# Second norm: the transposes of three query tiles done in 32x32 blocks on VectorE

### What does this kernel compute?

```python
x = x + attention(layernorm(x), wq, bq, wk, bk, wv, bv)      # 32 query heads, 8 key heads, D = 128, rotary, no mask
x = x + ffn_lora(layernorm(x), kernel, gate, lora_A, ...)    # one 4096x4096 product plus a rank-64 term
# layernorm: (x - mean) / sqrt(var + 1e-5) over 4096 columns
```

### What was edited?

Chunks 0 to 11 (the three query tiles whose second norm runs inside the attention) are no longer transposed by TensorE. VectorE transposes `xn2` in 32x32 blocks, four instructions of 128x1024 per chunk, into `xb`, which lies in the first half of the chunk's own input buffer `x1c`. Sixteen VectorE copies per chunk, each of 32 partitions by 1024 elements, then carry the blocks from one partition quarter to another, into the old layout of `xn2T`. A chunk's list is 17 steps long instead of 13 and starts at step 20 instead of 24. The loads of later chunks into `x1c` wait for the copies instead of for the apply. Chunks 12 to 15 keep TensorE's transposes.

```diff
 def ln2_base(c):
-    return 24 + 13 * c
+    return 20 + 17 * c
...
+    xb = [at(f"xb{i}", [128, 4, EC, 32], BF16, SB + (96 + 16 * i) * K1) for i in range(2)]
...
 # TensorE, stage B
                     for c in range(4):
-                        for b in range(4):
-                            if s == ln2_base(c) + 9 + 2 * b:
-                                pe_ln2_transposes(t, 4 * (tt - 1) + c, b)
-                        if s == ln2_base(c) + 17:
+                        if s == ln2_base(c) + 18:
                             pe_ax(t, 4 * (tt - 1) + c)
-                        if s == ln2_base(c) + 20:
+                        if s == ln2_base(c) + 21:
                             pe_axturn(t, 4 * (tt - 1) + c)
...
+    def dve_turn2(v, cc, k):
+
+        v.wait_ge(s_p2, 4 * cc + max(k, 1) + 1)
+        v.transpose(xb[cc % 2][:, :, 8 * k:8 * k + 8, :].rearrange("p q m a -> p m q a"),
+                    xn2[:, 1024 * k:1024 * k + 1024].rearrange("p (m q b) -> p m q b", q=4, b=32)).then_inc(s_vt, 1)
+
+    def dve_move2(v, cc, k):
+
         tt, c = divmod(cc, 4)
+        i, q = divmod(k, 4)
+        if k == 0:
+            v.wait_ge(s_vt, 4 * cc + 4)
+            if tt >= 1:
+                v.wait_ge(s_f, ffn_last(tt - 1, c))
+        mv2 = v.tensor_copy(xn2T[32 * q:32 * q + 32, :, c * 128 + 32 * i:c * 128 + 32 * i + 32],
+                            xb[cc % 2][32 * i:32 * i + 32, q, :, :])
+        if q == 3:
+            mv2.then_inc(s_e2, 1)
...
 # VectorE, stage B
-                        if b + 7 <= step < b + 11:
-                            dve_apply2(v, cc, step - b - 7)
-                        for k in range(4):
-                            if step == b + 10 + 2 * k:
-                                dve_t2evict(v, cc, k)
+                        if step == b + 7:
+                            dve_apply2(v, cc, 0)
+                            dve_apply2(v, cc, 1)
+                        if step in (b + 8, b + 10, b + 12, b + 13):
+                            dve_turn2(v, cc, (8, 10, 12, 13).index(step - b))
+                        if step in (b + 9, b + 11):
+                            dve_apply2(v, cc, 2 + (step - b - 9) // 2)
+                        if b + 14 <= step < b + 18:
+                            for k in range(4):
+                                dve_move2(v, cc, 4 * (step - b - 14) + k)
...
 # SyncE, sp_x1load and sp_x1late
         if cc >= 2:
-            y.wait_ge(s_p2, 4 * (cc - 1))
+            y.wait_ge(s_e2, 4 * (cc - 1))
...
         if c < 2:
-            y.wait_ge(s_p2, 4 * (11 + c))
+            y.wait_ge(s_e2, 4 * (11 + c))
```

More of the change, by code:

```diff
@@ L176, in build_program, with ps2 @@
     pOs = pO[:].rearrange("p (b r) -> p b r", r=512)[:, :, 128:128 + VP + 1:VP]
-    def ps2(tt, b):
-        return pF[1][:].bitcast(BF16) if tt < 3 else st[1][:, 512 * (b % 2):512 * (b % 2) + 512].bitcast(BF16)
+    def ps2(b):
+        return st[1][:, 512 * (b % 2):512 * (b % 2) + 512].bitcast(BF16)
     def psA(cc):
@@ L234, in build_program @@
     s_t2, s_e2 = sem("t2p"), sem("t2e")
+    s_vt = sem("vt")
     s_ax, s_axs, s_at, s_axe = sem("ax"), sem("axs"), sem("at"), sem("axe")
@@ L497, in pe_ln2_transposes @@
     def pe_ln2_transposes(t, cc, b):
-        tt, c = divmod(cc, 4)
+        c = cc - 12
         t.wait_ge(s_p2, 4 * cc + b + 1)
[L501 to L507, removed]
+        t.wait_ge(s_e2, 4 * cc + b - (1 if c + b > 0 else 0))
         for k in range(8):
             e = 8 * b + k
-            tr = t.transpose(ps2(tt, b)[:, k * 128:(k + 1) * 128], xn2[:, e * 128:(e + 1) * 128], idb[:])
+            tr = t.transpose(ps2(b)[:, k * 128:(k + 1) * 128], xn2[:, e * 128:(e + 1) * 128], idb[:])
         tr.then_inc(s_t2, 1)
@@ L518, in pe_ax @@
             t.wait_ge(s_ab, 32)
+            t.wait_ge(s_qr, 4 * H)
+        if tt in (1, 2) and c == 0:
+            t.wait_ge(s_fe, NFG * (tt - 1) + 30)
         if tt == 3 and c == 0:
@@ L736, in act_apply3 @@
         s.wait_ge(s_n2, cc + 1)
-        s.wait_ge(s_t2, 4 * (cc - 1) + q + 1)
+        if c == 0:
+            s.wait_ge(s_vt, 4 * (cc - 1) + q + 1)
+        else:
+            s.wait_ge(s_t2, 4 * (c - 1) + q + 1)
         n = 1024 if q < 3 else 768
@@ L772, in act_stage_b @@
                             act_rsqrt2(s, cc)
-                        if step == b + 18:
+                        if step == b + 19:
                             act_axs(s, cc)
-                        if step == b + 21:
+                        if step == b + 22:
                             act_ax(s, cc)
@@ L1019, in dve_apply2 @@
         if cc >= 1:
-            v.wait_ge(s_t2, 4 * (cc - 1) + q + 1)
+            v.wait_ge(s_vt, 4 * (cc - 1) + q + 1)
         v.tensor_scalar(xn2[:, q * 1024:(q + 1) * 1024], x1c[cc % 2][:, q * 1024:(q + 1) * 1024], rr[cc % 2][:, 0:1],
@@ L1040, in dve_aggr3, with dve_t2evict @@
         v.bn_aggr(mv[cc % 2][:], stat3[c % 2][:]).then_inc(s_a2, 1)
-    def dve_t2evict(v, cc, b):
-        tt, c = divmod(cc, 4)
-        v.wait_ge(s_t2, 4 * cc + b + 1)
-        if tt >= 1 and b == 0:
-            v.wait_ge(s_f, ffn_last(tt - 1, c))
+    def dve_turn2(v, cc, k):
[3 more added lines that the diff above has]
+    def dve_move2(v, cc, k):
+        tt, c = divmod(cc, 4)
+        i, q = divmod(k, 4)
[7 more added lines that the diff above has]
+            mv2.then_inc(s_e2, 1)
+    def dve_t2evict(v, c, b):
+        v.wait_ge(s_t2, 4 * c + b + 1)
+        if b == 0:
+            v.wait_ge(s_f, ffn_last(2, c))
         v.tensor_copy(xn2T[:, 8 * b:8 * b + 8, c * 128:(c + 1) * 128],
-                      ps2(tt, b).rearrange("p (c t) -> p c t", t=128)).then_inc(s_e2, 1)
+                      ps2(b).rearrange("p (c t) -> p c t", t=128)).then_inc(s_e2, 1)
     def dve_stage_b(v):
@@ L1101, in dve_stage_b @@
         for b in range(4):
-            dve_t2evict(v, 12, b)
+            dve_t2evict(v, 0, b)
             if b == 1:
@@ L1107, in dve_stage_b @@
         dve_f(v, LATE + 1)
-        dve_t2evict(v, 13, 0)
-        dve_t2evict(v, 13, 1)
+        dve_t2evict(v, 1, 0)
+        dve_t2evict(v, 1, 1)
         dve_nm2(v, 14)
-        dve_t2evict(v, 13, 2)
-        dve_t2evict(v, 13, 3)
+        dve_t2evict(v, 1, 2)
+        dve_t2evict(v, 1, 3)
         dve_heads3(v, 3, range(32))
@@ L1115, in dve_stage_b @@
         dve_f(v, LATE + 2)
-        dve_t2evict(v, 14, 0)
-        dve_t2evict(v, 14, 1)
+        dve_t2evict(v, 2, 0)
+        dve_t2evict(v, 2, 1)
         dve_nm2(v, 15)
-        dve_t2evict(v, 14, 2)
-        dve_t2evict(v, 14, 3)
+        dve_t2evict(v, 2, 2)
+        dve_t2evict(v, 2, 3)
         dve_f(v, LATE + 3)
         for b in range(4):
-            dve_t2evict(v, 15, b)
+            dve_t2evict(v, 3, b)
         for f in range(LATE + 4, 4 * NFG):
```

### What does the profiler show before the change?

How to read it: one execution, slowest core, us unless ns; L and a number is a source line. 1 busy time by engine, 2 the same in 40 slices (tenths; PEclk the granted TensorE clock), 3 DMA queues, 4 the chain that set the end, 5 groups by cost and what they waited for, 6 DMA issues and landing times.

```text
span 4708.7 us, 92131 instructions; the slowest of 8 cores (4694.2 to 4708.7 us)
## 1 busy us (share of the span) xinstructions
PE 4629.6 (98%) x35344; PEld 2675.9 (57%) x35344; DVE 1283.4 (27%) x2507; ACT 2603.9 (55%) x2522; POOL 176.9 (4%) x256
## 2 busy tenths in 40 slices
PE   6899999999999999999999999999999999999998
PEld 5444544445555555555566666666666666666644
DVE  5444544313333333333240010140000140101410
ACT  5401530014444444444678888878888878888700
POOL 0000000000000000000000000000000000000011
PEclk9999999999999999999999999999999999999999
DMA  9744774324555554455587876754453554444665
GB/s 238 153 98 113 164 143 86 69 76 123 125 125 131 125 128 127 119 135 126 114 223 145 178 173 145 208 163 117 105 136 106 158 143 113 113 128 113 195 158 129
DMA packets 377746, 643.52 MB, mean 137 GB/s; under 512 B 69675, under 2 KB 251947, under 8 KB 359467
## 3 DMA queue, kind: packets, MB, share of 16 engines
q1 hardware_dynamic: 306093, 498.20, 35.0%
q0 software_dynamic: 36288, 130.04, 19.2%
q10 hardware_dynamic: 34944, 9.39, 1.2%
HBM read 602.76 MB, written 131.22 MB: 156 GB/s over the span
## 4 chain that ended last, share of the span: by engine, by line
PE 95%; DMA 3%; DVE 1%; issue 0%; ACT 0%; SPq 0%; ACTq 0%; DVEq 0%; POOL 0%; POOLq 0%
PE pO L492 19%; PE pF L455 19%; PE st L477 18%; PE pF L558 18%; PE st L362 9%; PE st L355 8%; DMA xr<-x_full 1%; DMA xt<-x_full 1%; PE pF L325 1%; PE pF L565 1%; DMA qb<-q_d 0%; PE pF L510 0%; DMA WS<-wv 0%; PE pF L524 0%; DVE stat L797 0%
## 5 line engine op out<-in xcount | busy, mean ns | idle before, releaser
L723 ACT ACTIVATE PT<-st,shift_b 128x1024 bf16<-128x1024 f32 x2048 | 2265.1, 1113 | 888.6 <-PE st L477 887.9
L492 PEld LDWEIGHTS pO<-vb,PT 128*128 128x128 bf16 x16384 | 1093.2, 98 | 463.8 <-issue 6.4
L492 PE MATMUL pO<-vb,PT 128*128 128x129 bf16 x16384 | 1251.9, 220 | 1.0 <-issue 0.5
L477 PE MATMUL st<-qb,kb 128*128 128x512 bf16 x4096 | 1218.8, 379 | 5.4 <-DMA qb<-q_d 3.6
L558 PE MATMUL pF<-Wf,xn2T 128*128 128x512 bf16 x4096 | 1135.2, 379 | 1.3 <-DVE fo L993 0.9
L455 PE MATMUL pF<-T,Wq 128*128 128x512 bf16 x4096 | 1045.6, 379 | 0.0
L558 PEld LDWEIGHTS pF<-Wf,xn2T 128*128 128x128 bf16 x4096 | 394.7, 98 | 459.8 <-issue 5.6
L455 PEld LDWEIGHTS pF<-T,Wq 128*128 128x128 bf16 x4096 | 380.0, 98 | 362.8
L993 DVE COPY fo<-pF 128x512 f32<-128x512 f32 x128 | 88.4, 691 | 1623.5 <-PE pF L565 1623.5
L362 PE MATMUL st<-T,WS 128*128 128x512 bf16 x2048 | 442.4, 379 | 0.0
L477 PEld LDWEIGHTS st<-qb,kb 128*128 128x128 bf16 x4096 | 343.1, 98 | 173.5 <-issue 9.6
(11 more groups left out here) (87 smaller groups left out, 1544.3 us busy)
## 6 DMA issues: line engine op xcount, KB each, us to landing
Wf<-wfb_d SPq DMA_DIRECT2D x192, 512.0 KB, 6.4
vb<-v_d SPq DMA_DIRECT2D x32, 1040.0 KB, 9.1
Wq<-wq POOLq DMA_DIRECT2D x32, 1024.0 KB, 9.8
tab<-cs_q SPq DMA_DIRECT2D x128, 256.0 KB, 3.3
tab<-ss_q SPq DMA_DIRECT2D x128, 256.0 KB, 4.1
xs<-x_full SPq DMA_DIRECT2D x128, 256.0 KB, 4.4
out<-xs SPq DMA_DIRECT2D x128, 256.0 KB, 4.0
Wf<-wff POOLq DMA_DIRECT2D x64, 512.0 KB, 8.6
```

What stands on the lines that cost most here:

```text
L477: mm = t.matmul(st[p % 2][:, c * 512:(c + 1) * 512], keys[:, (2 * p + c) * 128:(2 * p + c + 1) * 128], qb[u % 2][:], start=True, stop=True)
L492: mm = t.matmul(pOt[b][:, 0:129], PT[G % NPT][:, c * 512 + b * 128:c * 512 + b * 128 + 128], vb[kk % 2][:, 2 * p + c, 0:129], start=(p == ...
L723: s.activation(PT[G % NPT][:], st[p % 2][:], AF.Exp, scale=1.0 / math.sqrt(128.0), bias=shift_b[:, 0:1]).then_inc(s_exp, 1)
```

### How long did it take before?

| | us |
|---|---|
| median of three runs (4697.54, 4701.9, 5196.52) | 4701.9 |
| the profiled execution, its time | 4710.21 |
| its span, the slowest core | 4708.7 |
| cores, lowest to highest span | 4694.2 to 4708.7 |
| TensorE busy | 4629.6 (98%) |
| ScalarE busy | 2603.9 (55%) |
| VectorE busy | 1283.4 (27%) |
| GpSimd busy | 176.9 (4%) |

### What happened to the run time?

New time over old: 1.0046, so close to no change.

The changed kernel takes 1.0046 of the time of the kernel before, 95% interval 1.0031 to 1.0061. Its runs are 4718.67, 4719.83 and 4721.05 us, against 4695.06 to 4701.9 us: 22 us slower, inside 2%. The forecast was 11 us faster. (In some executions of every kernel here the cores of one die or of both showed a lower granted clock and took longer; they are left out of all times, counts and ratios, which is why a median over all runs, 4934.36 us, says nothing.)

The account below looks back on a forecast made before the run. TensorE, busy 98% of the span, was taken as the bound: 25 us gained less 12 to 14 us of stalls at the LoRA product, net 11 us, gave 4691 us, range 4672 to 4745, with 0.93 for within 2%.

Parts of the forecast that it names:

- A batch of eight transposes costs TensorE 0.45 us of its own path, 21.6 us for 48, and some 4 us of waits at them go as well.: TensorE's steps with transposes: removing 48 batches saves 21.6 us, plus some 4 us waiting for VectorE's PSUM copies; 25 us gained.
- Transposes at 1.2 us, copies at 0.40 us.: VectorE's new work per chunk, estimated without a measured price: four transposes at 1.2 us, sixteen block copies at 0.40 us.
- VectorE is full, 22.9 us of work in 22.4 us of steps.: VectorE in the 68 steps of a tile: each chunk holds 22.9 us in 17 TensorE steps of 1.32 us, 22.4 us.
- It stalls about 1 us a chunk, 12 to 14 us in all twelve.: TensorE at the LoRA product, waiting for the last copy: first chunk 9.1 us against 7.5; 12 to 14 us in all.
- Nothing else.: Whole kernel: the net of 11 us counted only transposes and their waits saved against stalls at the LoRA product.
- The strongest way to the other side: copies at 0.62 us or transposes at half pace, 4733 us.: VectorE's burst: either adds about 3.5 us to each of twelve chunks, some 42 us more; no chance of its own.
- Nothing from the later loads.: Loads into x1c, now waiting for the copies: they still have 16 steps, 21 us, so no effect was expected.

### Why was the prediction wrong?

The main cause of the outcome: the sixteen 32-partition copies per chunk take 6.95 us in one burst on VectorE and end 2.1 to 4.9 us after TensorE has reached the LoRA product that reads them. In twelve chunks these waits are 33.6 us, and behind some of them TensorE's clock was lower, against 21.6 us of transposes saved. With only four of the sixteen copies made in eight of the twelve chunks, those eight waits vanished and the kernel came to 4691 and 4693 us, about 10 us under the kernel before.

Two things make the burst late. VectorE has next to no reserve: a chunk costs it 22.1 us of work, and with its waits for other engines at least 25.2 us in its steady stretches, where TensorE, with nothing to hold it up, takes 23.6 to 24.1 us. And the consumers stand close behind the burst: with the product one step (1.32 us) later the kernel took 4700.9 us in its one run, and with the product and ScalarE's Ln (a part of the next chunk's norm, which waits for VectorE's statistics behind the copies) both three steps later 4694.1 to 4699.3 us, all copies made. The kernel before took mostly 4699.6 to 4705.6 us beside these.

- *A batch of eight transposes costs TensorE 0.45 us of its own path, 21.6 us for 48, and some 4 us of waits at them go as well.* This held. Where the eight waits were gone, the dense stretches ran with no wait over 0.3 us. The new order of the lists, at no cost in the forecast, has a small one: by itself, with the transposes left on TensorE, it made the attention, from the first to the last QK product, 6 us longer on the median core (3392.4 against 3386.6 us), of which a wait of 2.7 us for an exp in the first tile stands in the changed kernel too.
- *Transposes at 1.2 us, copies at 0.40 us.* The transposes follow each other at 1.18 us (2.36 for two), as estimated. The copies do so at 0.434 us (6.95/16), 0.5 us more per chunk than estimated. A small miss, but on an engine with nothing to spare.
- *VectorE is full, 22.9 us of work in 22.4 us of steps.* The mechanism was right as far as the runs show. Measured are 22.1 us of work, to which at least 3.2 us of waits in its list must be added, against 23.4 us, as the steps also hold the 0.9 us LoRA product. The forecast's 22.9 included 1.5 us for small instructions and waits together, which was too little. Two attempts to move the lag show that it is not one badly placed consumer's: with the product three steps later TensorE waited 26.4 us for exps (0.9995 of the kernel before); with ScalarE's Ln three steps later as well it waited 17.4 us for the FFN eviction (0.9989, interval 0.9978 to 1.0000). The two runs also show that it is not all VectorE's load, for the attention, 3406.6 us in the changed kernel, came down to 3393.7 and 3382.4 us. That VectorE could not keep up under any order is argued from its sums and not shown.
- *It stalls about 1 us a chunk, 12 to 14 us in all twelve.* This is the step that failed. The waits were 2.1 to 4.9 us, 33.6 us in all. For a first chunk 9.1 us of work from the readout of PV on were set against 7.5 us of steps; measured were 9.8 us (3080.03 to 3089.8) against 6.9 (first chunk of the second tile). The forecast counted 1.6 us there and then took 1 us for all chunks; and it summed work over a period, though an in-order list whose entries also wait for ScalarE and for TensorE idles inside the period (6.9 us of 29.0 in the changed kernel, part of it because TensorE was itself held up).
- *Nothing else.* A term was missing: behind some of the waits TensorE ran at the lower level of its clock for a while. Two QK matmuls took 1.04 us behind a wait of 2.96 us, 0.59 us otherwise; over 106 us around the chunks of the first of the three tiles the mean granted clock fell from 0.98 to 0.90. Over the three tiles this is up to 15 us by the granted clock, more than the whole forecast gain. This size is read from traces; no run held the clock and the waits apart.
- *The strongest way to the other side: copies at 0.62 us or transposes at half pace, 4733 us.* The time did end on the other side, at 4720 us, but by the misses above and not by these prices. One of the prices was also wrongly added: four transposes at half pace are 4.8 us more per chunk, not 3.5.
- *Nothing from the later loads.* This held: no wait of size for one of these loads stands in the trace, with the new order alone or with the whole change.

The Trainium skill, page "VectorE: DVE Perf Modes", section "The TRN2 errata — SBUF-src ops pay a fixed extra latency per instruction", puts the measured fixed part of an SBUF copy at about 150 cycles. With the page's four elements a cycle and 0.96 GHz that makes an estimate of (150 + 256)/0.96 = 423 ns for a block copy; the trace agrees, 420 ns. By this estimate the sixteen copies would have been 6.8 us instead of 6.4.

### What carries over to other kernels?

When work moves off the busiest engine to one that is "27% busy", write out the receiver's list for the one stretch concerned: work, plus each wait that list order forces, against the donor's time for the same stretch, to a tenth of a microsecond; here the receiver was at 25.2 us or more and the donor at 23.4. If it does not fit, moving consumers later shrinks the wait and hands the rest on (33.6 us at the product, then 26.4 for exps, then 17.4 at the eviction). It is still worth a try in single steps: one step gave back most of the 22 us here, in one run, and the best order ended 5 us under the kernel before. What removed the wait was less work on the receiver. And price each wait of TensorE above its length, since the clock may be lower behind it.

### What did the runs show of the hardware that was not expected?

The back-to-back copies of 32x1024 bf16 within SBUF did not overlap: 0.434 us from one to the next at 0.420 us for one, while the 128x1024 copies out of PSUM that they replace took 0.69 us each. A copy of a quarter of the partitions within SBUF thus cost 63% of one of all of them out of PSUM, and sixteen cost 6.95 us where four cost 2.7. Each of these copies writes to another quarter of the partitions than the one before; no run has two in a row with the same quarters, so whether that keeps them apart is open.

Short waits can be followed by a lower clock, and not every time. Six microseconds around the end of four waits in the second tile (of 3.15, 2.96, 2.37 and 2.17 us), as start and end, length, busy time of PE, PEld, DVE, ACT and POOL with the instructions, granted clock, DMA share and GB/s:

```profile
3089.00:3095.00 6.00, 4.96 (x52) 3.11 (x53) 5.78 (x11) 1.63 (x3) 0.00 (x0) 0.72 1.04 407
3118.00:3124.00 6.00, 4.93 (x57) 3.63 (x58) 5.78 (x11) 2.04 (x3) 0.00 (x0) 0.72 0.68 248
3146.00:3152.00 6.00, 4.94 (x68) 3.49 (x68) 5.78 (x11) 3.00 (x4) 0.00 (x0) 1.00 0.00 1
3172.00:3178.00 6.00, 4.36 (x60) 3.04 (x61) 1.34 (x4) 2.50 (x4) 0.00 (x0) 1.00 0.41 154
```

Behind the first two the engine ran part of the time at 1.2 GHz, behind the last two at 2.4 GHz throughout; for a wait of 2.43 us in the first tile these six microseconds have 0.72 too.
